# A graph network's gathers: one of every sixty tiles fetched as 128 single rows by SyncE, with the node rows issued by ScalarE

**Profiler page.** The page is one execution under the profiler, slowest core; times in us unless marked ns, Lnnn a source line. Parts: engine busy times, 40 slices in busy tenths (PEclk is TensorE's granted clock), DMA queues, the critical chain, the costliest instruction groups (busy, mean ns, idle before and its releaser), DMA issues.

```text
span 12015.7 us, 167369 instructions
## 1 busy us (share of the span) xinstructions
PE 5925.5 (49%) x29601; PEld 5281.6 (44%) x29602; DVE 4947.1 (41%) x15465; ACT 2372.5 (20%) x6491; POOL 8981.8 (75%) x9460
## 2 busy tenths in 40 slices
PE   4455555555555445555555555544444444444444
PEld 4444444444444444444444444444444444444444
DVE  5344444444444334444444444443344434334334
ACT  2122222222222112222222222211111111111111
POOL 5777777777777677777777777767777777777777
DMA  5222222222222222222222222222222222222222
GB/s 165 78 81 81 81 81 81 81 81 81 80 80 80 76 78 81 81 81 80 80 80 81 80 80 81 80 76 78 79 79 79 79 79 79 79 79 79 79 79 73
DMA packets 783783, 981.13 MB, mean 82 GB/s; under 512 B 464824, under 2 KB 524346, under 8 KB 783353
## 3 DMA queue, kind: packets, MB, share of 16 engines
q0 software_dynamic: 300000, 615.00, 18.3%
q10 hardware_dynamic: 248583, 315.43, 8.4%
q1 hardware_dynamic: 235152, 50.25, 2.1%
HBM read 928.45 MB, written 51.36 MB: 82 GB/s over the span
## 4 chain that ended last, share of the span: by engine, by line
POOL 41%; issue 40%; DMA 8%; PE 4%; DVE 3%; POOLq 1%; DVEq 1%; ACT 1%; SPq 0%; ACTq 0%
POOL msg_all L597 41%; DMA msg_all<-gather_table,idx 8%; PE out_ps L862 4%; DVE ahot L1116 1%; ACT idx L701 1%; DVEq L1125 1%; DVE hot L1097 1%; POOLq L320 0%; POOLq L617 0%; DVE logit L1111 0%; POOLq L616 0%; SPq L460 0%; DVE zw L1105 0%; DVEq L1097 0%; PE zr_ps L842 0%
## 5 line engine op out<-in xcount | busy, mean ns | idle before, releaser
L597 POOL DMA_INDIRECT msg_all<-gather_table,idx x9375 | 8905.1, 950 | 2908.4 <-issue 2776.5
L862 PE MATMUL out_ps<-ahot,msg_all 128*128 128x32 f32 x18750 | 4386.5, 403 | 5523.5 <-DVE ahot L1116 5500.5
L862 PEld LDWEIGHTS out_ps<-ahot,msg_all 128*128 128x128 f32 x18750 | 4139.1, 329 | 6016.9 <-DVE ahot L1116 3369.3
L1092 DVE TENSOR_TENSOR z<-zr_ps,msg_all 128x320 f32<-128x320 f32 x1875 | 922.1, 492 | 6186.7 <-DMA msg_all<-gather_table,idx 6160.8
L747 ACT ACTIVATE msg_all<-zr_ps 128x320 f32<-128x320 f32 x1875 | 819.9, 437 | 3915.3 <-PE zr_ps L855 3914.0
L855 PE MATMUL zr_ps<-right,left_ring 117*128 117x128 bf16 x9375 | 1335.4, 308 | 418.6 <-DVE left_ring L1087 404.2
L752 ACT ACTIVATE a<-logit,cur 128x5 f32<-128x5 f32 x1875 | 561.0, 299 | 4870.7 <-DVE logit L1111 4070.0
L855 PEld LDWEIGHTS zr_ps<-right,left_ring 117*128 117x128 bf16 x9375 | 1095.6, 157 | 510.3 <-issue 472.9
L1105 DVE SCALAR_TENSOR_TENSOR zw<-z,cur 128x320 f32<-128x320 f32 x1875 | 909.7, 485 | 0.0
L1111 DVE TENSOR_REDUCE logit<-zw 128x5 f32<-128x320 f32 x1875 | 901.2, 481 | 0.1
L1087 DVE TENSOR_SCALAR left_ring<-rel_ring,pidx 96x640 bf16<-96x640 int16 x1875 | 836.8, 446 | 42.0 <-DMA right<-p_table 23.2
(11 more groups left out here) (116 smaller groups left out, 1305.6 us busy)
## 6 DMA issues: line engine op xcount, KB each, us to landing
rel_ring<-dst_minus_base ACTq DMA_DIRECT2D x936, 240.0 KB
msg_all<-gather_table,idx POOLq DMA_INDIRECT x9375
right<-p_table SPq DMA_DIRECT2D x1875, 12.0 KB
left_ring<-attr_parts ACTq DMA_DIRECT2D x936, 22.5 KB
left_ring<-attr_parts ACTq DMA_DIRECT2D x939, 7.5 KB
left_ring<-attr_parts ACTq DMA_DIRECT2D x936, 15.0 KB
gather_table<-tabs ACTq DMA_DIRECT2D x98, 128.0 KB, 1.9
p_table<-pparts ACTq DMA_DIRECT2D x98, 96.0 KB, 2.0
```

The source lines that it names most:

```text
L597: pool.indirect_dma_start(out=msg[k][:, j, 0:2 * C], out_offset=None, in_=table, in_offset=bass.IndirectOffsetOnAxis(ap=idx[:, at, j:j + 1 ...
L862: t = pe.matmul(out_ps[:, par, 0:WIN], msg[k][:, j, C:3 * C], ahot[:, par, j, :], start=(j == 0), stop=(j == TILES - 1))
L1092: dve.tensor_tensor(z[:, :, :], z_part(k % 2), msg[k][:, :, 0:C], ALU.add).then_inc(s_zsum, 1)
```

**Timings so far.**

| what | value |
|---|---|
| time, median of 3 runs | 12038.45 us |
| span of the profiled execution | 12015.7 us |
| GpSimd busy | 8981.8 us (75%) |
| TensorE busy, matmuls | 5925.5 us (49%) |
| VectorE busy | 4947.1 us (41%) |
| ScalarE busy | 2372.5 us (20%) |
| indirect gathers | 9375 |
| loads of node rows by SyncE | 1875, 12.0 KB each |
| mean DMA traffic | 82 GB/s |

**Computes.**

```python
h = jnp.maximum(_layernorm(x), 0.0)
for l in range(3):
    h_in = h
    hx = h @ W_node[l]
    ef = relu(edge_attr @ W_e1[l] + b_e1[l]) @ W_e2[l] + b_e2[l]
    xi = hx[dst]
    xj = hx[src]
    att_in = concatenate([xi, xj, edge_attr], axis=-1)
    a = sigmoid(relu(att_in @ Wa1[l] + ba1[l]) @ Wa2[l] + ba2[l])
    msg = a * (xj + ef)
    out = segment_sum(msg, dst, num_segments=n) + bias[l]
    out = _layer_norm(out, ln_g[l], ln_b[l])
    if l < 2:
        out = relu(out)
    h = out + h_in
x = x + h
```

**Change tried.** In every stride of twelve supertiles but for the layer's last single supertile, GpSimd leaves out the fifth tile of the twelfth supertile (52 tiles a layer). SyncE fetches that tile's 128 rows with one transfer each of 512 bytes into one of two staging tiles, spread over the stride, and then copies the staging tile into the message buffer with one transfer. The byte offsets of the rows are worked out once for all layers by ScalarE, kept in DRAM, and brought to SyncE 128 at a time; SyncE reads them into registers eight at a time. VectorE waits for that tile by a semaphore of its own. The loads of the destination nodes' rows go from SyncE to ScalarE, behind its loads of the edges' data. The loops of all engines run by strides of three rounds of four supertiles, where some ran by rounds.

```diff
+LOADED = 8
+LOADS_OF_STEP = (2, 1, 1, 2, 1, 2, 1, 2, 1, 2, 1, 0)
+ROW_BYTES = 512
...
+        row_d = dram("single_row_offsets", [2, PERIODS + 1, P], I32)
...
+        staged = sb("staged", [P, 2, 2 * C])
+        row_at = sb("row_at", [1, 2, P], I32)
...
@@ SyncE @@
-                    if k == 0:
-                        _, bases = nc.values_load_multi_w_load_instructions(
-                            base_i[0:1, bass.ds(s, 1 if alone else SLOTS)], engines=[mybir.EngineType.SP],
-                            min_val=0, max_val=N - 1)
-                        round_rows[:] = [nc.s_assert_within(base + l * NPAD, 0, L * NPAD - WIN) for base in bases]
-                    width = 1 if alone else PAIR
-                    sp.wait_ge(s_zr, freed(l, s + width - 1, SLOTS))
-                    for n in range(width):
-                        load_right(k + n, round_rows[k + n], s_ld[k // PAIR])
-                supertiles(sp, [(0, step)])
+                def offsets(g, m, u):
+                    sp.dma_start(row_at[:, u, :], row_d[bass.ds(l & 1, 1), bass.ds(g, 1), :].rearrange("o g p -> (o g) p")).then_inc(s_at[u], 16)
+
+                def single_rows(g, m, u, n):
+                    if n == 0:
+                        sp.wait_ge(s_at[u], (l * (PERIODS // 2 + (u == 0)) + m) * 16 + 16)
+                        mark(sp)
+                        sp.wait_ge(s_tile, (l * PERIODS + g) * 16 + 16)
+                        mark(sp)
+                    first = sum(LOADS_OF_STEP[:n]) * LOADED
+                    for at in range(first, first + LOADS_OF_STEP[n] * LOADED, LOADED):
+                        _, offs = nc.values_load_multi_w_load_instructions(
+                            row_at[0:1, u, at:at + LOADED], engines=[mybir.EngineType.SP], min_val=0,
+                            max_val=(2 * NPAD - 1) * ROW_BYTES,
+                            skip_runtime_bounds_check_because="the sources are nodes, as in the indices of the gathers")
+                        for j, off in enumerate(offs):
+                            sp.dma_start(staged[at + j:at + j + 1, u, :].bitcast(U8),
+                                         bytes_[:, bass.ds(off, ROW_BYTES)]).then_inc(s_one[u], 16)
+
+                def hand_over(m, u, s):
+                    sp.wait_ge(s_one[u], (l * (PERIODS // 2) + m + 1) * (16 * P))
+                    mark(sp)
+                    sp.wait_ge(s_sc, freed(l, s, SLOTS))
+                    mark(sp)
+                    sp.dma_start(msg[SLOTS - 1][:, TILES - 1, 0:2 * C], staged[:, u, :]).then_inc(s_tile, 16)
+
+                def strides(m):
+                    for u in range(2):
+                        g = m * 2 + u
+                        for n in range(STRIDE):
+                            if n == 2 and not (isinstance(g, int) and g == 0):
+                                hand_over(m if u else m - 1, 1 - u, g * STRIDE - 1)
+                            if LOADS_OF_STEP[n]:
+                                single_rows(g, m, u, n)
+                            if n == 3:
+                                offsets(g + 1, m + u, 1 - u)
+                offsets(0, 0, 0)
+                strides(0)
+                with sp.Fori(1, PERIODS // 2) as m:
+                    strides(m)
+                hand_over(PERIODS // 2 - 1, 1, PERIODS * STRIDE - 1)
...
@@ GpSimd @@
-                    gather(k, s_gat[k])
-                supertiles(pool, [(0, step)])
+                    gather(k, s_gat[k], tiles=tiles)
+                with pool.Fori(0, PERIODS) as g:
+                    for n in range(STRIDE):
+                        step(g * STRIDE + n, n % SLOTS, TILES - 1 if n == STRIDE - 1 else TILES)
+                step(S - 1, 0, TILES)
...
@@ ScalarE @@
+            act.wait_ge(s_rsrc, 32)
+            for half in range(2):
+                act.activation(row_off[:, half, :], row_src[:, :], ACT.Identity, bias=half_byte[0:PERIODS + 1, half:half + 1],
+                               scale=float(ROW_BYTES)).then_inc(s_roff, 1)
+            act.wait_ge(s_roff, 2)
+            act.dma_start(row_d.rearrange("h g p -> g h p"), row_off[:, :, :]).then_inc(s_rofd, 16)
...
                 def pair_loads(s, k, many):
                     edge_loads(act, s, k, many, s_ld[k // PAIR])
-
+                    _, bases = nc.values_load_multi_w_load_instructions(
+                        base_i[0:1, bass.ds(s, many)], engines=[mybir.EngineType.Activation],
+                        min_val=0, max_val=N - 1)
+                    for n in range(many):
+                        p_row = nc.s_assert_within(bases[n] + l * NPAD, 0, L * NPAD - WIN)
+                        act.dma_start(right[0:PICK, k + n, 0:C],
+                                      ptable[bass.ds(p_row, WIN)].rearrange("n t c -> (n t) c")).then_inc(s_ld[k // PAIR], 16)
...
@@ VectorE @@
                     dve.wait_ge(s_r, done(l, s))
-                    dve.wait_ge(s_gat[k], (uses(l, i, k) + 1) * (16 * TILES))
+                    if k == SLOTS - 1:
+                        g, r = turn
+                        dve.wait_ge(s_gat[k], fetched(l, g, r))
+                        if r == TURN - 1:
+                            dve.wait_ge(s_tile, (l * PERIODS + g) * 16 + 48)
+                    else:
+                        dve.wait_ge(s_gat[k], (uses(l, i, k) + 1) * (16 * TILES))
                     dve.tensor_tensor(z[:, :, :], z_part(k % 2), msg[k][:, :, 0:C], ALU.add).then_inc(s_zsum, 1)
```

More of the change, by code:

```diff
@@ L30 @@
 BF16 = mybir.dt.bfloat16
+U8 = mybir.dt.uint8
 I32 = mybir.dt.int32
@@ L57 @@
 BEYOND_STEPS = 9
+LOADED = 8
+LOADS_OF_STEP = (2, 1, 1, 2, 1, 2, 1, 2, 1, 2, 1, 0)
+ROW_BYTES = 512
 def gnn_kernel(nc, x, src_t, dst_t, dst, eattr_t, w_node, w_node_t, w_e1, b_e1, w_e2, b_e2,
-               wa1, ba1, wa2, ba2, bias, ln_g, ln_b, ident, ones, window_row, part_mask, ones_bf, first_node, out):
+               wa1, ba1, wa2, ba2, bias, ln_g, ln_b, ident, ones, window_row, part_mask, ones_bf, first_node, src, out):
     N, C = x.shape
@@ L66, in gnn_kernel @@
     ROUNDS = S // SLOTS
+    PERIODS = ROUNDS * SLOTS // STRIDE
+    TURN = STRIDE // SLOTS
     T = E // P
@@ L78, in gnn_kernel @@
     assert GROUPS % 2 == 0 and BLOCKS % LB == 0 and ROUNDS * SLOTS % STRIDE == 0 and N + LATE < 1 << 15
+    assert PERIODS == LATEST + LOOPED and LATEST > 1 and PERIODS % 2 == 0 and len(LOADS_OF_STEP) == STRIDE and ROW_BYTES == 8 * C
     assert REST > 0 and WIN == 1 << WIN_BITS
@@ L152, in gnn_kernel @@
         right = sb("right", [P, SLOTS, 2 * C], BF16)
+        staged = sb("staged", [P, 2, 2 * C])
+        row_at = sb("row_at", [1, 2, P], I32)
+        row_src = sb("row_src", [PERIODS + 1, P], I32)
+        row_off = sb("row_off", [PERIODS + 1, 2, P], I32)
+        half_byte = sb("half_byte", [P, 2])
         ain = msg_all[:, 0:2 * SPLIT].rearrange("p (u n) -> p u n", u=2)
@@ L257, in gnn_kernel @@
         s_lp = [sem(f"new_p_table_written{u}") for u in range(2)]
+        s_rsrc = sem("single_row_sources_landed")
+        s_roff = sem("single_row_offsets_made")
+        s_rofd = sem("single_row_offsets_written")
+        s_at = [sem(f"single_row_offsets_landed{u}") for u in range(2)]
+        s_one = [sem(f"single_rows_landed{u}") for u in range(2)]
+        s_tile = sem("single_row_tile_landed")
         s_cur = sem(
@@ L290, in mark, with fetched, rounds @@
             eng.sem_inc(s_mark, 1)
+        turn = []
+        def fetched(l, g, r):
+            own = STRIDE // SLOTS * 16 * TILES - 16
+            return l * (PERIODS * own) + g * own + (r + 1) * (16 * TILES) - (16 if r == TURN - 1 else 0)
         def supertiles(eng, stages, nodes=(), between=None):
             last = S - 1 + max((lag for lag, _ in stages), default=0)
-            def rounds(i, first):
+            def rounds(g, r, first):
+                i = g * TURN + r
                 for k in range(SLOTS):
                     for lag, body in stages:
+                        back = (k - lag) // SLOTS
+                        turn[:] = (g, r + back) if r + back >= 0 else (g - 1, r + back + TURN)
                         body(i + (k - lag) // SLOTS, i * SLOTS + (k - lag), (k - lag) % SLOTS)
-                    if first is not None:
-                        g, r = first
+                    if first:
                         for at, body in nodes:
@@ L316, in supertiles @@
                     if n >= lag:
+                        turn[:] = (0, 0)
                         body(0, n - lag, n - lag)
[L318 to L327, removed]
+            for r in range(1, TURN):
+                rounds(0, r, False)
+            with eng.Fori(1, LATEST) as g:
+                for r in range(TURN):
+                    rounds(g, r, False)
+            with eng.Fori(LATEST, LATEST + LOOPED - 1) as g:
+                for r in range(TURN):
+                    rounds(g, r, True)
+            for r in range(TURN):
+                rounds(LATEST + LOOPED - 1, r, True)
             for n in range(ROUNDS * SLOTS, last + 1):
@@ L330, in supertiles @@
```

(29 more changed lines are left out.)

**Estimate beforehand.** GpSimd was taken to bound the kernel, with about 1.25 us from one gather to the next. From 12038 us, 195 us saved by 156 fewer gathers and 21 us of added costs gave about 11865 us, range 11838 to 11985 us.

**Effect.** Run time went down by 1.5%.

The changed kernel took 11858.58 us (median of 4 runs, 11855.46 to 11860.55), the kernel before 12037.85 us in the same comparison: ratio 0.985, 95% interval 0.9836 to 0.9864, 179 us less. 11865 us had been predicted.

The account below looks back on a forecast made before the run.

Parts of the forecast that it names:

- the prediction's main term: GpSimd: 156 gathers left out at about 1.25 us each take 195 us off the bounding engine.
- rather 50 us: SyncE: offsets need no arithmetic, so rows at 0.35 us, like ScalarE's issues, would give some 50 us.
- Two terms: SyncE: sixteen register loads at 0.30 us add 5 us; waits and two larger transfers perhaps 1 us.
- The bound of 72 us: SyncE: 128 issues at 0.51 us, register loads and the rest take 72 us, just within twelve supertiles' 73.8 us.
- The strongest way to the other side: SyncE becomes the bound: offsets cost 147 and 18 ns, tile 93 us, kernel near 14850 us; slower by over 0.2%: 0.20.
- the 20% given to slower: Whole kernel: chance 0.20 that the change makes it slower by over 0.2%.
- 21 us were set aside: Offsets' preparation and later node rows: 5 us once, 2 us each layer; small transfers slowing gathers: 10 us in all.
- The forecast of 173 us less: Whole kernel: 12038 - 195 + 21, about 11865 us; faster by over 0.2% had chance 0.76.
- 1.3 us and some register work: ScalarE: two row loads per pair, about 1.0 us issue plus 0.3 us, hidden in its 2.98 us logits wait.

Follow-up runs that it names:

- run 555: No run label: over the changed kernel's profiled run, 555 of 1875 sigmoids waited for ScalarE's issues, 2168.9 us in all; in the kernel before, none did.

**Why the prediction was right.**

**The main cause: one gather in sixty left the engine that bounds the kernel.** This was the prediction's main term, 156 gathers x 1.25 = 195 us. With every other part of the change in place and only the gathers put back, the kernel took 11.3 us more than the kernel before; the changed kernel, each against the kernel before of its own occasion, took 194.0 us less. The 156 gathers are thus worth 205 us. With no single rows in either kernel they are worth 12087.23 - 11874.47 = 212.8 us, both on one occasion. On the pages GpSimd's gathers with the time before them fill 11889 us with all of them (8978.1 + 2910.7) and 11681 us without the 156 (8818.1 + 2863.0). Of that difference of 208 us, 156 x 944 ns and the 47.7 us less of idle time before gathers make 195 us, which is the prediction's term. The other 13 us are in the rare longer gathers, which differ by more than that between executions that gather alike.

**GpSimd stayed the bound, because SyncE had the time.** The prediction bounded SyncE's work at 72 us in a stride (twelve supertiles) of 73.8 us: 66 us for 128 rows at 0.51 us, 5 us for sixteen register loads at 0.30 us, 1 us for the rest. It expected rather 50 us, with rows at 0.35 us because the offsets come as finished byte addresses. The work measured 59 us, and 14.9 us of wait a stride were left over. The rows were as expected: a MOVE of 29 ns and an issue of 225 ns with no arithmetic, and a block of 104 rows with twelve loads took 44.54 us, which leaves (44.54 - 12 x 0.784) / 104 = 0.34 us from one row to the next, 43 us in all. Two terms were too small. A load of eight registers took 784 ns where 300 ns had been taken from loads of four, so the sixteen are 12.5 us and not 5. The rest is some 3 us and not 1, half of it a pause of 3.1 us each time SyncE's loop of two strides begins anew, which the prediction did not have. The bound of 72 us held since its row was dearer than the real one by more than these two terms; that is luck in part.

**The strongest way to the other side was real, and one argument decides it.** The prediction's rival had each offset pay the 147 and 18 ns of register work that the node rows paid, which would make SyncE the bound at 93 us a stride and end near 14850 us. With only the run-time check of the offsets' bounds put back the kernel took 14671.46 us in its one run (the kernel before 12082.41 us), with 92.3 us a stride and exactly 147 and 18 ns on each row. The rival's total was right, its parts were not: it took 0.68 us a row and 0.30 us a load. There a block of 104 rows with twelve loads and one pause of 2.53 us took 72.47 us, so a row took (72.47 - 2.53 - 12 x 0.784) / 104 = 0.58 us, and a load 0.784 us: one error made up for the other. It did not occur because the kernel skips the check, by the argument `skip_runtime_bounds_check_because`. The diff shows that argument, so the 20% given to slower were more than the diff left open; the rows of the kernel before alone could not tell which part of the 147 ns was the check's.

**The costs beside it were small, and smaller than forecast.** 21 us were set aside (5 once, 2 at each of three layers, 10 for slower gathers). With the gathers kept and the single rows still fetched the kernel took 11.3 us more than before; with the rows left out as well 4.8 us more, which cannot be told from nothing. So the node rows on ScalarE, the loops and the offsets' preparation are at most a few us together, and the 19,968 single-row transfers 6.5 us with all gathers kept and 11.3 us without the 156. The forecast of 173 us less met 179 us on one occasion and 194 us on another; that 11865 us lay within 7 us of the 11858.58 us measured is luck in part. The Trainium skill says in "DMA: Bandwidth & Descriptors", section "Issuing engines are not separate DMA queues", that transfers from every issuing engine end on the same 16 DMA engines, and that spreading them saves the issuing sequencer's time alone. The runs agree: what was gained is GpSimd's time for its gathers, and the rows still pass through DMA engines that were 28% busy before and 30% after (5000 to 5700 us).

**ScalarE's part was under-estimated and did not matter.** Predicted were 1.3 us and some register work for its two new loads per pair; the sequence of issues grew from about 1.5 to 4.1 us, since the register load took 742 ns there and about 0.7 us of register work followed. There the sigmoid waited 3.93 us for the issues and no more for the logits, where it had waited 2.98 us for these; over the run 555 of 1875 sigmoids waited for the issues, 2168.9 us in all. With this move and all gathers kept, and no single rows, the time was within 4.8 us of the kernel before, so the delay costs next to nothing. That the ring of four supertiles takes it up is likely and was not tested.

**What to carry to other kernels.**

When one engine issues all the irregular transfers and is full, an idle queue can take a share of them even at a hundred times the number of instructions: 128 transfers, with 59 us of SyncE's time a stride in all, replaced one gather of 1.25 us on GpSimd, and 194 of the 205 us that the gathers are worth stayed as a gain. The share is set by the idle queue's time in one period, and that has a cliff: 0.26 us more per row turned a gain of 1.6% into a loss of 21%. So price the helper's period down to the register work of each issue, keep address arithmetic and checks out of it, and look for a wait that is left over in every period.

**What the runs showed of the hardware.**

- A load of eight registers took SyncE 784 ns (median), a load of four 299 ns; ScalarE took 720 ns for its loads of two. The number of values does not explain this; what does was not tried. The Trainium skill gives a floor of about 600 ns for a register load ("DMA: Bandwidth & Descriptors", section "Latency and other measured facts"); the 299 ns lie below that, and the measurement decides.
- SyncE's blocks of 104 rows alternate between about 44.6 and 48.4 us. The longer ones hold the place at which its loop, two strides long, begins anew. With the bounds check put back, the chain that ended last shows it right behind the loop's branch (L590), after 80 of the 104 rows (start, duration):

```profile
6123.42 0.04 SPq L590
6123.51 0.05 SPq L590
6123.56 2.53 issue
6126.09 0.06 SPq L590
```

  In the trace of the changed kernel SyncE's branch at the loop's end stands 75 times. Behind 72 of them, where the loop goes round once more, SyncE issues nothing for 3.1 us (median), and each time one packet of 8 KB of the queue that carries instructions starts in the pause; behind the other three, each layer's last, it goes on after about 0.05 us and no packet starts. In the kernel without the 256 unrolled row transfers of the loop the time behind the branch is 0.12 us (median), and no packet starts in it. That queue moved 602 packets in the changed kernel, 42 in the kernel before and 64 without the unrolled transfers. From the page after (packets, MB, share of 16 engines):

```profile
q14 instruction: 602, 4.92, 0.1%
```

  So the return of a long loop costs a pause with an instruction packet in it, and the return of a short one does not. From which length on was not tried.
- The kernel before took 12038 us on one occasion and 12082 and 12085 us on two others, with a granted TensorE clock of 1.0 in every run that lists it. A gather's median was 944 or 945 ns on every page; the mean was 950 ns on the first page, 954 ns on the page after and 955 to 958 ns on the later ones. Rare longer gathers make the difference; what lengthens them was not tried.
